# Tile FFN: six seats for lots of weights, blocks dealt over the lots, gathers that leave out empty blocks

### What is the reference?

```python
N, D, T, DH, GRID = 1024, 512, 64, 128, 16
xn = layernorm(x) * gamma + beta
tile_sigs = sign(Wd.mean(axis=1))
cluster_sigs = sign(tile_sigs.reshape(8, 8, D).mean(1))
best_c = argmax(sign(xn) @ cluster_sigs.T, axis=-1)
tidx = best_c * 8 + argmax(scores of the 8 tiles of best_c)
h = einsum('nd,nhd->nh', xn, Wd[tidx])
hn = sigmoid(h)
idx = clip(int(hn * GRID), 0, GRID - 1)
hs = spline_bases[tidx][idx] + spline_slopes[tidx][idx] * (hn * GRID - idx)
y = einsum('nh,ndh->nd', hs, Wu[tidx]) * scale[tidx]
out = x + y
```

### What does the change do?

`route` gives block b the seat b // 24 of lot b % 24, where it was seat b % 4 of lot b // 4; a token's slot is computed anew from that by eight small VectorE instructions. The tile number of an unused block is no longer held to the last tile, so its rows of weights lie past the table, and the gathers have a bounds check that leaves such rows out. All 96 gathers are still issued and all 24 lots are still worked on. The seats that may stay empty (the third and fourth of each lot) are set to zero once at the start, three lots by VectorE, three by ScalarE. The ring has six lots, two of them in buffers that are free in this stage, and weights are asked for three lots ahead of the lot in the loop.

```diff
--- before.py
+++ after.py
@@ route
-        tile_of = m.sb("tile_of", [P, NBK])
...
-                dve.tensor_scalar(past[:, :], k.iotaf[0:T, 0:NBK], endcol[:, :], None, ALU.is_ge).then_inc(passed, 1)
+                dve.tensor_scalar(past[:, :].rearrange("t (l u) -> t l u", u=LB), k.iotaf[0:T, 0:NBK].rearrange("t (u l) -> t l u", u=LB),
+                                  endcol[:, :], None, ALU.is_ge).then_inc(passed, 1)
...
-                c.then(dve.tensor_copy(slot_i[:, :], top[:, :]))
+                c.mark(dve.tensor_copy(slot_i[:, :], top[:, :]))
+                c.then(dve.tensor_scalar(best[:, :], top[:, :], float((LB - 1) * BT * NL), None, ALU.is_ge))
+                c.mark(dve.tensor_scalar(slot_i[:, :], slot_i[:, :], BT - 1, None, ALU.bitwise_and))
+                for u in range(LB - 2, 0, -1):
+                    c.then(dve.scalar_tensor_tensor(best[:, :], top[:, :], float(u * BT * NL), best[:, :], ALU.is_ge, ALU.add))
+                c.mark(dve.tensor_copy(nw[:, :], slot_i[:, :]))
+                c.then(dve.scalar_tensor_tensor(top[:, :], best[:, :], float(BT - P * NL) / LB, top[:, :], ALU.mult, ALU.add))
+                c.then(dve.scalar_tensor_tensor(top[:, :], nw[:, :], -float(LB - 1) / LB, top[:, :], ALU.mult, ALU.add))
+                c.then(dve.tensor_scalar(slot_i[:, :], top[:, :], float(LB), None, ALU.mult))
...
-                c.then(dve.tensor_scalar(tile_of[:, :], tiles[:, 0:NBK], float(T - 1), float(P), ALU.min, ALU.mult))
-                c.then(dve.tensor_scalar(weight_i[:, :], tile_of[:, :], k.lane[:, :], None, ALU.add))
+                c.then(dve.tensor_scalar(weight_i[:, :], tiles[:, 0:NBK], float(P), k.lane[:, :], ALU.mult, ALU.add))
@@ tile_ffn
+        R6 = 6
         w = m.sb("w", [P, R4, LB, ROW])
+        more = m.sb("more", [P, 2, ROW])
+        flat = [z[:, :, :].rearrange("p t d -> p (t d)") for z in spare]
+        places = [[w[:, r, u, :] for u in range(LB)] for r in range(R4)] + [
+            [z[:, u * ROW:(u + 1) * ROW] for u in range(LB - 1)] + [more[:, j, :]] for j, z in enumerate(flat)]
+        seat = lambda n, u: places[n % R6][u]
+        cleared, cleared_a = m.sem("cleared"), m.sem("cleared_a")
...
                 def weights(n):
-                    if n >= R4:
-                        pool.wait_ge(summed, n - R4 + 1)
+                    if n >= R6:
+                        pool.wait_ge(summed, n - R6 + 1)
+                    elif n < 3:
+                        pool.wait_ge(cleared, n + 1)
+                    else:
+                        pool.wait_ge(cleared_a, 2 * n - 5)
                     for u in range(LB):
-                        pool.indirect_dma_start(out=w[:, n % R4, u, :], out_offset=None, in_=table, in_offset=bass.IndirectOffsetOnAxis(
-                            ap=weight_i[:, LB * n + u:LB * n + u + 1], axis=0)).then_inc(w_got[n % R4], 16)
+                        pool.indirect_dma_start(out=seat(n, u), out_offset=None, in_=table, in_offset=bass.IndirectOffsetOnAxis(
+                            ap=weight_i[:, LB * n + u:LB * n + u + 1], axis=0), bounds_check=T * P - 1, oob_is_err=False).then_inc(w_got[n % R6], 16)
                 tokens(0)
                 weights(0)
                 tokens(1)
+                for n in range(1, R6 - 3):
+                    weights(n)
                 for n in range(NL):
                     if n + 2 < NL:
                         tokens(n + 2)
-                    if n + 1 < NL:
-                        weights(n + 1)
+                    if n + R6 - 3 < NL:
+                        weights(n + R6 - 3)
...
+                def clear(z):
+                    act.activation(z, k.ones[:, 0:1].broadcast_to([P, z.shape[1]]), ACT.Copy, scale=0.0).then_inc(cleared_a, 1)
+                clear(w[:, R4 - 1, LB // 2:LB, :].rearrange("p u r -> p (u r)"))
+                for n in range(R4, R6):
+                    for u in range(LB // 2, LB):
+                        clear(seat(n, u))
...
+                for r in range(R4 - 1):
+                    dve.memset(w[:, r, LB // 2:LB, :], 0.0).then_inc(cleared, 1)
```

More of the change, by code:

```diff
@@ L2407, in _, with tile_ffn @@
                 dve.wait_ge(tiled, 1)
-                c.then(dve.tensor_scalar(tile_of[:, :], tiles[:, 0:NBK], float(T - 1), float(P), ALU.min, ALU.mult))
-                c.then(dve.tensor_scalar(weight_i[:, :], tile_of[:, :], k.lane[:, :], None, ALU.add))
+                c.then(dve.tensor_scalar(weight_i[:, :], tiles[:, 0:NBK], float(P), k.lane[:, :], ALU.mult, ALU.add))
                 dve.wait_ge(listed, 1)
                 c.then(dve.tensor_copy(token_i[:, :], tokens[:, 0:NL]))
-def tile_ffn(nc, k, table, rows_t, y_t, weight_i, token_i, room):
+def tile_ffn(nc, k, table, rows_t, y_t, weight_i, token_i, room, spare):
     with ExitStack() as ctx:
@@ L2437, in tile_ffn @@
         rowed, copied = m.sem("rowed"), m.sem("copied")
-        w_got = [m.sem(f"w_got{i}") for i in range(R4)]
+        w_got = [m.sem(f"w_got{i}") for i in range(R6)]
         x_got = [m.sem(f"x_got{i}") for i in range(R4)]
@@ L2444, in tile_ffn @@
         HG = GRID // 2
-        side = lambda n, u, s: w[:, n % R4, u, W_BASE:W_BASE + 2 * GRID].rearrange("p (f g) -> p g f", f=2)[
+        side = lambda n, u, s: seat(n, u)[:, W_BASE:W_BASE + 2 * GRID].rearrange("p (f g) -> p g f", f=2)[
             :, s * HG:(s + 1) * HG, :].unsqueeze(3).broadcast_to([P, HG, 2, BT])
@@ L2482, in down @@
                 def down(n):
-                    pe.wait_ge(w_got[n % R4], 16 * LB * (n // R4 + 1))
+                    pe.wait_ge(w_got[n % R6], 16 * LB * (n // R6 + 1))
                     pe.wait_ge(laid, n + 1)
@@ L2488, in down @@
                         for c in range(KD):
-                            i = pe.matmul(rb[n % 2][blk(u), 0:P], xt[:, n % 2, c, blk(u)], w[:, n % R4, u, c * P:(c + 1) * P],
+                            i = pe.matmul(rb[n % 2][blk(u), 0:P], xt[:, n % 2, c, blk(u)], seat(n, u)[:, c * P:(c + 1) * P],
                                           start=(c == 0), stop=(c == KD - 1), tile_position=(0, u * BT))
@@ L2503, in up @@
                     for u in range(LB):
-                        i = pe.matmul(yb[n % 2][blk(u), :], hs[:, n % 2, blk(u)], w[:, n % R4, u, W_UP:W_UP + D],
+                        i = pe.matmul(yb[n % 2][blk(u), :], hs[:, n % 2, blk(u)], seat(n, u)[:, W_UP:W_UP + D],
                                       start=True, stop=True, tile_position=(0, u * BT))
@@ L2555, in scale @@
                         i = act.activation(hs[:, n % 2, blk(u)], spline[:, n % 2, blk(u)], ACT.Copy,
-                                           scale=w[:, n % R4, u, W_SCALE:W_SCALE + 1])
+                                           scale=seat(n, u)[:, W_SCALE:W_SCALE + 1])
                     i.then_inc(scaled, 1)
@@ L2640, in _, with layer1_ffn @@
                     sp.wait_ge(stored[b], 16 * (NL // 2))
-def layer1_ffn(nc, k, a, rest, xn, xt, rows_t, slot_i, weight_i, token_i, out):
+def layer1_ffn(nc, k, a, rest, x1, xn, xt, rows_t, slot_i, weight_i, token_i, out):
     with ExitStack() as ctx:
@@ L2648, in layer1_ffn @@
         table = a["tile_table"]
-        tile_ffn(nc, k, table, rows_t, y_t, weight_i, token_i, xt)
+        tile_ffn(nc, k, table, rows_t, y_t, weight_i, token_i, xt, (x1, xn))
         got, stored = [m.sem(f"got{i}") for i in range(NT)], m.sem("stored")
@@ L2703, in program @@
         with part(nc):
-            layer1_ffn(nc, k, a, x, xn, xt, rows_t, slot_i, weight_i, token_i, out)
+            layer1_ffn(nc, k, a, x, x1, xn, xt, rows_t, slot_i, weight_i, token_i, out)
 def lay_out(name, v):
```

### Where does the old version spend its time?

How to read it: one execution, slowest core, us unless ns; L and a number is a source line. 1 busy time by engine, 2 the same in 40 slices (tenths; PEclk the granted TensorE clock), 3 DMA queues, 4 the chain that set the end, 5 groups by cost and what they waited for, 6 DMA issues and landing times. The chain is left out here.

```text
span 2259.2 us, 25981 instructions
## 1 busy us (share of the span) xinstructions
PE 1613.4 (71%) x6760; PEld 844.2 (37%) x6800; DVE 1589.2 (70%) x2918; ACT 803.7 (36%) x3567; POOL 1197.8 (53%) x1109
## 2 busy tenths in 40 slices
PE   5897799679634999946789885595009999536562
PEld 2443244444333556524334353232004444234331
DVE  7968964877865212207299999978687999857775
ACT  5537844512200111101177777666000000235442
POOL 0087777860067677764167677753005555136652
PEclk9899999679856999978889999899557999768876
DMA  4000000000062467412388888877208999258884
GB/s 158 1 2 2 2 2 1 2 6 1 1 224 94 161 231 244 148 19 90 133 276 291 274 273 283 268 236 194 38 0 276 310 309 312 94 200 304 293 288 168
DMA packets 137745, 350.54 MB, mean 155 GB/s; under 512 B 33903, under 2 KB 34159, under 8 KB 137226
## 3 DMA queue, kind: packets, MB, share of 16 engines
q0 software_dynamic: 69504, 178.12, 26.2%
q1 hardware_dynamic: 68122, 171.04, 21.6%
HBM read 290.82 MB, written 58.25 MB: 155 GB/s over the span
## 5 line engine op out<-in xcount | busy, mean ns | idle before, releaser
L647 POOL DMA_INDIRECT edge_low<-final_low,l_low_at x264 | 304.0, 1152 | 185.4 <-DVE l_low_at L945 105.2
L1483 POOL DMA_INDIRECT score_left<-gat_left,k_src_i x272 | 308.7, 1135 | 137.2 <-issue 58.3
L466 POOL DMA_INDIRECT edge_final<-final_low,final_at_i x264 | 268.0, 1015 | 212.3 <-PEq L262 119.3
L1603 ACT ACTIVATE score_spare<-score_prod 128x65 f32<-128x65 f32 x1088 | 262.7, 243 | 66.1 <-DVE score_prod L1647 66.1
L1586 PE MATMUL score_z<-gats_nxr,score_hot 128*128 x790 | 200.2, 393 | 103.4 <-DVE score_prod L1643 94.1
L1797 POOL DMA_INDIRECT agg_left<-gat_left,k_src_i x136 | 135.5, 996 | 235.7 <-ACTq L1780 138.0
L1830 PE MATMUL agg_acc<-agg_wx,agg_to 128*128 128x512 f32 x544 | 236.5, 598 | 0.0
L1603 ACT ACTIVATION_READ_ACCUMULATOR score_spare<-score_prod 128x1 f32 x1088 | 203.4, 187 | 0.0
L1643 DVE TENSOR_TENSOR score_prod<-score_left,score_z 128x1024 f32<-128x1024 f32 x136 | 165.5, 1217 | 39.5 <-DMA score_left<-gat_left,k_src_i 21.5
L1810 DVE TENSOR_TENSOR agg_wx<-agg_left,gat_alpha 128x1024 f32<-128x1024 f32 x136 | 165.7, 1218 | 7.3 <-DMA agg_left<-gat_left,k_src_i 7.3
L1647 DVE TENSOR_TENSOR score_prod<-score_prod,gats_att 128x1024 f32<-128x1024 f32 x136 | 165.6, 1218 | 0.0
(11 more groups left out here) (594 smaller groups left out, 3128.6 us busy)
## 6 DMA issues: line engine op xcount, KB each, us to landing
gat_kept<-score_left SPq DMA_DIRECT2D x68, 520.0 KB, 4.6
agg_left<-gat_kept SPq DMA_DIRECT2D x68, 520.0 KB, 4.5
moew_w<-in_L_ffn_W SPq DMA_DIRECT2D x16, 2048.0 KB
sig_w<-in_tile_table SPq DMA_DIRECT2D x8, 2048.0 KB, 14.8
score_row<-edge_local SPq DMA_DIRECT2D x34, 256.0 KB, 5.1
tile_out<-tile_y SPq DMA_DIRECT2D x24, 256.0 KB, 5.4
score_left<-gat_left,k_src_i POOLq DMA_INDIRECT x272, 4.7
edge_low<-final_low,l_low_at POOLq DMA_INDIRECT x264, 2.1
```

The source lines that it names most:

```text
L466: pool.indirect_dma_start(out=self.table, out_offset=bass.IndirectOffsetOnAxis(ap=self.at_i[:, c:c + 1], axis=0), in_=self.low[:, c, :], i ...
L647: pool.indirect_dma_start(out=low_t, out_offset=bass.IndirectOffsetOnAxis(ap=low_at[:, c:c + 1], axis=0), in_=low[:, c, :], in_offset=None ...
L1483: pool.indirect_dma_start(out=left[:, n % RING, u, :], out_offset=None, in_=table, in_offset=bass.IndirectOffsetOnAxis(ap=k.src_i[:, LOT * ...
L1603: i = act.activation(spare[:, h, :], prod[:, n % PRODS, 1, h, :], ACT.Copy, accum_out=alpha[:, out(n, 1)][:, h:h + 1])
```

### How long did it take before?

| what | before |
|---|---|
| time, median of 3 (lowest to highest) | 2266.76 us (2264.94 to 2268.07) |
| the profiled execution's own time | 2261.18 us |
| its span in the profile | 2259.2 us |
| VectorE busy in the span | 1589.2 us (70%) |
| TensorE busy | 1613.4 us (71%) |
| GpSimd busy | 1197.8 us (53%) |
| ScalarE busy | 803.7 us (36%) |
| first gather of tokens of the tile FFN begins at | 2003.91 us |
| last up projection begins at | 2235.8 us |

### What did the forecast say?

The prediction took the lots to be bound by weights arriving late. From 2266.8 us, 36 us gained in the lots, less 1.3 us for routing and 2 us at the start, net 33 us, gave 2234 us, range 2218 to 2258.

### What happened to the run time?

The kernel now needs 0.95% less time.

The kernel after the change takes 2244.15 us (median of 4, 2242.88 to 2246.01) against 2267.41 us before it in the same comparison: ratio 0.9905, 95% interval 0.9889 to 0.9921. That is 23.3 us less, against a forecast of 33 us less (2234 us).

The account below looks back on a forecast made before the run.

Parts of the forecast that it names:

- the lots were bound by weights arriving late: In the loop over lots: a lot took 8.8 us, with GpSimd waiting 38.6 us and TensorE 31.2 us of 140.
- a lot goes from 8.8 to 7.3 us: In the loop over lots: 24 lots at 1.5 us less each, 36 us gained.
- VectorE is what binds next: In the loop over lots: VectorE, busy 6.6 us per lot, would set the pace after the change.
- GpSimd's 6.7 us for a lot: GpSimd's gathers: four of weights at 1.05 plus 0.23 us issue, one of tokens at 1.31 plus 0.31 us.
- the loop is opened twice: In the weights' loop: asking three lots ahead instead of one, and unused blocks moving no bytes, about a third of weights' traffic.
- The estimate of 60 to 70 used blocks: In the weight gathers: with 1024 tokens on 64 tiles, 60 to 70 of 96 blocks would be used.
- the clears and the later tokens of lot 2 cost 2 us: At the stage's start: clears, and lot 2's token gather behind eight weight gathers, give back 2 us.
- the routing costs 1.3 us more: Ahead of the first gather: about six more dependent small VectorE instructions, some 0.2 us each, give back 1.3 us.
- The rival, that the bounds check makes gathers dearer on GpSimd: Weight gathers on GpSimd: 0.8 us more each, a lot 9.9 us, 26 us lost, 2296 us; chance of slower 0.12.

### Why was the prediction right in direction, and why the gain came out 10 us smaller?

A lot is four blocks of 32 tokens with their weights, and the ring is the buffers that hold the weights of several lots, a seat for each block. The main cause of the gain of 23.3 us (2267.41 to 2244.15 us) is the ring of six lots of weights in place of four. With the ring alone, all blocks gathered as before, the kernel took 2236.13 us, 33.1 us less than its comparison's 2269.22 us; with dealing and left-out rows alone, on a ring of four, it took 2268.03 us, no gain within its interval.

- That the lots were bound by weights arriving late, in a loop from the up projection that frees a seat, over GpSimd's gathers, to the down projection: held. In 140 us of the trace before, the gathers waited 38.6 us for seats and TensorE 31.2 us for weights; after the change both rows show none. The loop took 11.5 us (median, from the end of the up projection to the down projection that had waited). With six lots, where it waits for nothing, TensorE comes to a lot's down projection 7.4 to 9.2 us after the up projection of the lot four before, and 22 to 24 us after that of the lot six before: four lots are too few for the loop and six are enough.
- That a lot goes from 8.8 to 7.3 us, 36 us in all: held in size. Measured from spline to spline it went from 8.78 to 7.25 us, 23 x 1.53 = 35.2 us. VectorE is what binds next, as said: 92.7 us busy of 100 from 2070 to 2170 us. GpSimd's 6.7 us for a lot was too low: the 0.23 us of issue spread the gaps of the gathers that had no wait over all of them, and such a gap is 0.30 us, which makes it 7.0 us.
- That the loop is opened twice, once by asking three lots ahead and once by leaving out the rows of unused blocks: the first holds for the seats and not for the order of asking, as lots took 7.24 us too with six lots asked one ahead; the second was wrong. The estimate of 60 to 70 used blocks was too low: 9.76 MB fewer are 18 blocks, so 78 are used. And the bytes did not bind: with the ring alone the DMA engines were busy all the time (a share of 1.01, 383 GB/s), no matmul waited for weights, and lots took 7.11 us, less than with the rows left out. Before the change the waits were not for want of bandwidth but because the asking came too late. That a lot still came out at the forecast is luck as far as this half goes: the ring alone was enough.
- That the clears and the later tokens of lot 2 cost 2 us: this is the term that was mis-sized. The start, from the first gather to the first spline, went from 27.78 to 36.54 us, 8.8 us lost. 6.7 us of it is the order of GpSimd's queue: with six lots of seats but weights asked for one lot ahead, as before, the start took 29.8 us and the kernel 2236.03 us. The other 2.0 us stay with that order too; the first weight gather then waits 1.59 us for the first clear, where the gap before was 0.30 us. What was overlooked is that TensorE transposes lot 2's tokens ahead of lot 1's down projection and that VectorE's work on lot 0 holds bits of lot 1, so tokens late by eight gathers stop three engines. Moving only lot 2's tokens forward shortened the start by 6.6 us and left the time at 2245.84 us, since lot 3's tokens then came late: 14.16 us between the first two splines.
- That the routing costs 1.3 us more: held, 1.2 us (7.54 against 6.31 us from the cast to the first gather).
- The rival, that the bounds check makes gathers dearer on GpSimd: there, but small. At the start of the stage a gather takes 0.99 to 1.00 us instead of 0.94, and amid the lots 1.19 instead of 1.05 us (1.09 with the ring alone, without the check), not the 0.8 us more that would have made the kernel slower.

The sum of what was measured: 35.2 - 8.8 - 1.2 = 25.2 us, against 23.3 us of the medians; the 2 us between lie within what the earlier stages vary from one execution to another (the routing's first cast came between 1997.60 and 2008.50 us in the traces of these kernels). That the whole change gains less than its ring alone (2244.15 against 2236.13 us) is, by the traces, 1.2 us of routing, 2.5 us of a longer start (36.54 against 34.08 us) and 23 x 0.14 = 3.2 us in the lots, 6.9 of the 8.0 us. Of the 3.2 us in the lots, 2.0 lie in a few long ones: steps from spline to spline are mostly 7.1 us in both kernels, but four take 7.9 to 8.1 us with the whole change and two 7.9 to 8.0 us with the ring alone. In each of these the up projection ran at a granted clock of TensorE of 0.50 to 0.60 and took 1.7 to 1.9 us, not 1.06 us at 1.00. The last of the four and the up projection ahead of it, in the timeline of the kernel after:

```profile
2196.07 1.07 PE L2524 MATMUL tile_yb<-tile_w,tile_hs 128*32 128x512 f32 x8 [1.57 <-ACT tile_hs L2575]
...
2203.14 1.74 PE L2524 MATMUL tile_yb<-tile_w,tile_hs 128*32 128x512 f32 x8 [3.36 <-ACT tile_hs L2575]
```

Whether the rows left out bring on the lower clock was not tried and stays open.

### What carries over to other kernels?

A ring is sized by the time from a seat set free to its data landed, here 11.5 us, measured against the time until its next user comes (7.4 to 9.2 us with four lots, 22 to 24 us with six), not by the bytes: DMA engines that look 80 to 90% busy beside an engine waiting for them may just be asked too late. Where the queue is held back by free seats alone, asking further ahead in program order gained nothing here, and at the start it puts bulky transfers ahead of the small ones that the first steps need; look at what each engine's first instructions wait for. A change of two halves is to be run half by half: here one half gave all of the gain and the other took some of it.

### What did the runs show of the hardware?

- Rows left out of a gather by its bounds check are not left out of the packets: GpSimd's queue had 69504 with and without them, 2304 more of all being under 512 B. Nor is such a gather shorter on GpSimd: with the check a gather of used blocks took 0.99 to 1.00 us at the start, where it took 0.94 us without, and of the 18 gathers whose rows are all left out, 11 took 0.99 us as well in the kernel that asks one lot ahead.
- The DMA engines held 376 to 383 GB/s over two windows of 50 us, moving rows of 4.2 KB to SBUF beside the stores, while TensorE waited for no weights.
- TensorE's granted clock rose with the waits gone: 0.74 to 0.84 in the 50 us windows from 2050 to 2200 us before, 0.86 to 0.93 after. One level is 1.2 and the other 2.4 GHz; in the kernel before, the down projection of a lot took 3.8 to 4.5 us behind waits for weights of 3 us and more, and mostly 2.46 to 2.73 us behind shorter ones.
